# The transposes of gathered rows in a recommendation tower: the first three groups of a tile stand one slot further ahead, those of the first tile at a tenth of the first unit

## The edit

The list of steps alone is changed; the amount of work is the same. The five transposes of tile 0 move from 0.35 to 0.97 of the first unit to 0.1 to 0.55 of it. For every later tile, groups 0 to 2 move into the slot before (0.4 to 1.0 of it; for tile 1, 0.6 to 1.0 of the first unit), and groups 3 and 4 stand at 0.0 to 0.35 of the tile's own slot (0.3 to 1.0 for the last tile).

```diff
-        tr = lambda t: [("T", t, q) for q in range(NT)]
+        tr = lambda t, a=0, b=NT: [("T", t, q) for q in range(a, b)]
...
-                steps += spread((0.0, 1.0, os(0, range(NP))), (0.35, 0.97, tr(0)))
+                steps += spread((0.0, 1.0, os(0, range(NP))), (0.1, 0.55, tr(0)), (0.6, 1.0, tr(1, 0, 3)))
...
-            a = [(0.0, 1.0, os(i, range(cut))), (0.05, 0.8, tr(2 * i - 1)), (r, r + 0.01, [("R", 2 * i - 2)])]
+            a = [(0.0, 1.0, os(i, range(cut))), (0.0, 0.35, tr(2 * i - 1, 3)), (0.4, 1.0, tr(2 * i, 0, 3)), (r, r + 0.01, [("R", 2 * i - 2)])]
...
-            steps += spread((0.0, 1.0, os(i, range(cut, NP))), (0.05, 0.8, tr(2 * i)),
+            steps += spread((0.0, 1.0, os(i, range(cut, NP))), (0.0, 0.35, tr(2 * i, 3)), (0.4, 1.0, tr(2 * i + 1, 0, 3)),
                             (0.3, 0.31, [("R", 2 * i - 1)]), (0.9, 0.91, [("S", 2 * i - 2)]))
...
-        steps += spread((0.0, 1.0, ms(UNITS - 2)), (0.05, 1.0, tr(last)), (0.3, 0.31, [("R", last - 1)]))
+        steps += spread((0.0, 1.0, ms(UNITS - 2)), (0.3, 1.0, tr(last, 3)), (0.3, 0.31, [("R", last - 1)]))
```

## The computation

```python
e = jnp.stack([tbl_f[ids[:, f]] for f in range(27)], axis=1)   # 2048 x 27 x 128
z = einsum('bnd,bmd->bnm', e, e)[:, i, j]                      # i < j: 351 products per sample
h = concatenate([z, dense_ctx], axis=1)                        # 2048 x 367
h = maximum(h @ W_top1 + b_top1, 0)                            # 512
h = maximum(h @ W_top2 + b_top2, 0)                            # 256
y = h @ W_top3                                                 # 2048 x 1
```

## Where the time went without the edit

| what | value |
|---|---|
| median of three runs | 429.66 us |
| the profiled execution, its span | 432.16 us, 430.3 us |
| TensorE matmul busy | 377.0 us (88%), x3232 |
| GpSimd busy | 293.3 us (68%) |
| GpSimd gathers | x272, 1075 ns mean, about 0.30 us of issue ahead of each |
| GpSimd idle until a transpose freed a slot | 7.0 us, 5 times; 1.78 us of it before 59.59 us |
| TensorE's transposes | x272, 43.6 us busy, first at 27.4 us, last at 397.6 us |
| chain that ended last | PE 77%, issue 9%, DMA 6%, POOL 3% |

### Its profile

One profiled execution on the slowest core, in us unless ns is written; L12 is line 12 of the kernel. 1 busy time (PEld: TensorE's weight loads), 2 busy tenths in 40 slices (PEclk: granted clock), 3 DMA queues, 4 the chain that ended last, 5 costly groups with the idle time before them and its releaser, 6 DMA issues.

```text
span 430.3 us, 8386 instructions
## 1 busy us (share of the span) xinstructions
PE 377.0 (88%) x3232; PEld 368.2 (86%) x3232; DVE 207.5 (48%) x458; ACT 195.0 (45%) x433; POOL 293.3 (68%) x280
## 2 busy tenths in 40 slices
PE   0585999978999899998999899989999899979637
PEld 0575999978999899998999899989999899979636
DVE  1798556633548152834457243834467253801102
ACT  2353445444543555345443554445433555345513
POOL 4888768777777777777777777777767776870000
PEclk9999899999999999999999999999999999998969
DMA  8997356444345452534445342635345343413020
GB/s 202 247 237 182 97 130 154 98 109 97 93 102 124 90 119 77 126 98 92 103 99 130 81 109 75 144 80 113 93 95 125 79 105 85 91 51 70 13 47 2
DMA packets 80430, 45.87 MB, mean 107 GB/s; under 512 B 62781, under 2 KB 69301, under 8 KB 80390
## 3 DMA queue, kind: packets, MB, share of 16 engines
q1 hardware_dynamic: 64184, 16.78, 19.1%
q0 software_dynamic: 8704, 17.84, 16.9%
q10 hardware_dynamic: 7502, 10.70, 9.9%
HBM read 38.37 MB, written 6.93 MB: 105 GB/s over the span
## 4 chain that ended last, share of the span: by engine, by line
PE 77%; issue 9%; DMA 6%; POOL 3%; DVE 2%; ACT 1%; SPq 0%; ACTq 0%; POOLq 0%
PE psO L399 32%; PE psG L412 23%; PE psM L418 16%; PE psT L384 6%; DMA big<-in_tbl 5%; POOL E L368 3%; DVE onehot L481 1%; DMA E<-in_tbl,ids_sb 1%; DVE low L467 1%; ACT high L549 1%; SPq L281 0%; ACT hidden L601 0%; DVE Zs L501 0%; DVE Zs L494 0%; ACT big L577 0%
## 5 line engine op out<-in xcount | busy, mean ns | idle before, releaser
L368 POOL DMA_INDIRECT E<-in_tbl,ids_sb x272 | 292.4, 1075 | 94.0 <-issue 82.2
L399 PE MATMUL psO<-onehot,high 125*128 125x256 f32 x704 | 184.1, 296 | 21.6 <-DVE onehot L481 21.6
L481 DVE TENSOR_SCALAR onehot<-index,numberf 125x512 fp32r<-125x512 int32 x352 | 163.7, 504 | 65.3 <-PE psO L399 63.3
L399 PE MATMUL psO<-onehot,low 125*128 125x256 f32 x704 | 175.9, 285 | 0.0
L399 PEld LDWEIGHTS psO<-onehot,high 125*128 125x128 f32 x704 | 135.9, 193 | 23.6 <-DVE onehot L481 23.4
L399 PEld LDWEIGHTS psO<-onehot,low 125*128 125x128 f32 x704 | 136.4, 194 | 0.0
L412 PE MATMUL psG<-big 128*108 128x108 f32 x1024 | 105.0, 263 | 6.3 <-issue 5.5
L412 PEld LDWEIGHTS psG<-big 128*108 128x108 f32 x1024 | 102.3, 174 | 8.8 <-issue 7.7
L590 ACT COPY big<-psG 108x432 f32<-108x432 f32 x128 | 66.4, 518 | 40.6 <-PE psG L412 39.2
L418 PE MATMUL psM<-Zs,W_sb 128*128 128x256 f32 (+2 forms) x336 | 50.4, 298 | 21.6 <-issue 18.7
L562 ACT COPY big<-psT 128x384 f32<-128x384 f32 (+1 forms) x80 | 42.0, 525 | 55.3 <-PE psT L384 54.1
(11 more groups left out here) (20 smaller groups left out, 48.4 us busy)
## 6 DMA issues: line engine op xcount, KB each, us to landing
index<-in_ids_o ACTq DMA_DIRECT2D x40, 256.0 KB
spread_rows<-big SPq DMA_DIRECT2D x62, 84.5 KB
E<-in_tbl,ids_sb POOLq DMA_INDIRECT x272, 2.7
big<-in_tbl SPq DMA_DIRECT2D x6, 448.0 KB
big<-in_tbl SPq DMA_DIRECT2D x4, 560.0 KB
Z<-spread_rows SPq DMA_DIRECT2D x16, 128.0 KB
spread_rows<-big SPq DMA_DIRECT2D x62, 21.1 KB
Z<-spread_rows SPq DMA_DIRECT2D x16, 47.5 KB
```

Source lines behind the costliest of these rows:

```text
L368: pool.indirect_dma_start(E[:, n % ER, :], None, tables[GATHERED[f]], bass.IndirectOffsetOnAxis(ap=ids_sb[:, t, f:f + 1], axis=0),).then_i ...
L399: last = pe.matmul(psO[kk % 2][:, a * UB:(a + 1) * UB], part[:, chunk, :], onehot[n % OR][:, a, :], start=(c == 0 and a == 0 and part is h ...
L481: dve.tensor_scalar(onehot[n % OR][:], index[kk % IR][0:VR, :, :], numbers[:, c:c + 1], None, ALU.is_equal).then_inc(onehot_ready, 1)
```

## On the chip

Slower: a run takes 1.7% more time than it did.

The changed kernel takes 437.66 us (median of four runs, 435.22 to 439.20) against 429.81 us before, measured beside it: a ratio of 1.0174, with a 95% interval of 1.0124 to 1.0225. It is 7.5 us slower by that ratio. The profiled execution has a span of 437.4 us, against 430.3 us.

A forecast was written before the change was run, and what follows sets the result against it. TensorE was taken to bound the kernel from the third unit on, with GpSimd's gathers close behind in the first two. The sum was 8.2 - 2.4 = 5.8 us more, 435.5 us, range 431 to 439 us.

The forecast's parts named there:

- The main cause: Before tile 2's Gram stage, TensorE must wait for eleven features of tile 3, which GpSimd cannot supply sooner; slower, chance 0.77.
- Where the gathers would land: Eleventh gather of tile 3 lands about 99.1 us; tile 2's Gram stage starts near 101 us, 9 to 10 us late.
- The allowance on it: A landing shorter than 4.20 us and less VectorE use while TensorE waits may take 2 us off the Gram stage's lateness.
- The stops in the first unit: They lie ahead of the stop at tile 2's Gram stage and are covered by it; no size given.
- What comes back: A transpose group, about 0.4 us, before the first product of six units fills part of its 1.3 us wait: 2.4 us.
- The transposes taken out of the slot before the last tile: Save little: the chain of tower layers there is as long as the last one, which has no transposes.
- The way to a faster kernel: Gathers run so far ahead that TensorE never waits for them; filled waits alone remain: 427.2 us; faster, chance 0.13.

## Afterwards

### Why the prediction was right in its cause, and where its sum was off

- **The main cause.** The change is slower because in the first two units TensorE, which works in order, now asks for eleven features of tile 3 before the Gram stage of tile 2, and GpSimd can't have them there sooner: it gathers almost without a stop (before the change it waited 2.1 us of the first 120 us for a free slot). Waits for gathered rows rose from 1.5 to 12.2 us, and that Gram stage started at 101.65 instead of 91.33 us. With the gathers of the first two tiles left out, these waits were gone and the same change was 3.9 us faster than the kernel before with the same left out (421.36 against 425.27 us). That shows the supply to be the cause and not the order.
- **Where the gathers would land.** It was worked out that the eleventh gather of tile 3 lands near 99.1 us, 4.2 us after its start, by 1.21 us per gather, and that the Gram stage starts near 101 us. That gather started at 95.41 us, half a microsecond later than this implies, its transposes ran at 99.05 us and the stage started at 101.65 us. The step held, with some luck in the sizes: 1.21 us is the rate of 19 gathers in 23 us alone (16 in 22 us are 1.38 us each), and the eleven took 1.28 us each (81.30 to 95.41 us). TensorE's last stop was for the eighth gather of tile 3, not the eleventh; it came to the last transposes late, at a lower clock.
- **The allowance on it failed.** From the 9 to 10 us, up to 2 us were taken off, for a landing shorter than 4.20 us and for a GpSimd that would run faster while TensorE and VectorE wait. That made the term 8.2 us; it measured 10.3 us. GpSimd started as many gathers as before (16 from 43 to 65 us, 16 to 87 us and 19 to 110 us). The eighth gather of tile 3 landed 3.90 us after its start, but 16 one-hot products behind that stop took 3.11 us, where 16 of them at 62.91 us had taken 1.90 us. A lower clock of TensorE behind its stops was not in the sum.
- **The stops in the first unit are covered by the later one.** Said, and shown: with the transposes of tiles 0 and 1 back in their own places and the rest of the change kept, the kernel took 437.81 us, and the Gram stage of tile 2 started at 101.37 us. Tile 0 moved alone cost 2.8 us (433.51 against 430.69 us) in the kernel before, so the stops are not free, only hidden behind a larger one.
- **What comes back was mis-sized twice, and the errors offset each other.** A transpose group in front of the first product of each unit was to give back 0.4 us in six units, 2.4 us. The wait there fell from 1.3 to 1.0 us, and the stretch from the Gram stage of tile 2 to that of tile 14 became 1.8 us shorter (1.6 us where both kernels left out the gathers of tile 0, 1.5 us where they left out those of tiles 0 and 1). The transposes taken out of the slot before the last tile were said to save little; that slot became 0.9 us shorter (0.9 and 0.8 us in these two pairs). Together that is 2.3 to 2.7 us, near the 2.4 us forecast, by luck. The part behind the Gram stage of tile 15 was 0.5 us shorter too, 30.85 to 30.32 us, but not by the change: in the two pairs it was 0.4 us longer with the change and the same.
- **The sum.** In the traces it is 10.3 - 3.2 = 7.1 us, with those 0.5 us among the 3.2 us, against 8.2 - 2.4 = 5.8 us forecast. The time of 437.66 us lies 2.2 us over the 435.5 us forecast and inside 431 to 439 us. The way to a faster kernel that was named, gathers so far ahead that TensorE never waits for them, did occur, but only with two tiles' gathers left out, where those of tile 2 began at 36.65 us.
- **Open.** A deeper ring was not tried. A later start of the new places, once GpSimd is ahead, was not tried either.

### What to carry to other kernels

Moving a consumer forward in an in-order list cost nothing here in the steady state, where it only shifts a phase, and was paid once, where the shift begins: the producer has to be ahead by as much there. Before such a move, find in the trace how long the producer stands waiting for a free buffer in that stretch. Here GpSimd waited 2.1 us of the first 120 us, and TensorE's waits for its rows rose by 10.7 us.

### What the runs showed of the hardware that was not expected

**The clock fell behind TensorE's stops.** Of the 10.3 us by which the Gram stage of tile 2 is late, the waits explain 10.7 - 5.9 = 4.8 us (for gathers up, for one-hot operands down), and the 11 transposes moved ahead of it some 1.2 us at 0.11 us each. The other 4 us are neither a wait in the trace nor more work: up to there TensorE is busy 5.4 us longer (72.07 against 66.67 us), of which the transposes are 1.2 us, and the granted clock is 0.93 instead of 0.98. The stretches of the changed kernel around the last stop show it (us; busy us and instructions of TensorE, its weight loads, VectorE, ScalarE and GpSimd; granted clock; DMA share; GB/s):

```profile
85.00:91.50 6.50, 6.50 (x59) 6.50 (x58) 4.96 (x10) 2.29 (x7) 4.97 (x5) 1.00 0.48 96
91.50:95.50 4.00, 1.72 (x16) 1.52 (x14) 1.92 (x4) 0.53 (x2) 3.04 (x4) 1.00 0.74 155
95.50:101.65 6.15, 5.37 (x32) 5.19 (x32) 2.79 (x7) 2.21 (x6) 4.66 (x5) 0.72 0.30 83
```

and single matmuls of it, before the stop 0.12 us apart, and behind it 0.21 us apart, which is the lower of the two levels, 1.2 and 2.4 GHz:

```profile
92.81 0.28 PE L399 MATMUL psO<-onehot,high 125*128 125x256 f32 x1
92.93 0.28 PE L399 MATMUL psO<-onehot,low 125*128 125x256 f32 x1
...
97.34 0.41 PE L399 MATMUL psO<-onehot,high 125*128 125x256 f32 x1
97.56 0.41 PE L399 MATMUL psO<-onehot,low 125*128 125x256 f32 x1
```

The engine stood 2.28 us for a gather, and the clock fell about a microsecond after it had gone on; from 99.88 us the matmuls are 0.12 us apart again. The Trainium skill, page "TensorE: Matmul & The Clock Gate", section "What's actually happening", says that the throttled state is the default and that activity releases it; the trace agrees, with 1.00 in the busy 6.5 us ahead of the stop and 0.72 behind it. With the gathers of the first two tiles left out there were no stops for gathers in the changed kernel, the clock up to the Gram stage of tile 2 was 1.00 with and without the change, and the busy times differed by 0.4 us (66.28 and 65.88 us). No run changed the clock alone, so that the whole 4 us are the clock's is not shown.

**One gather of 3.5 us.** The median gather takes 0.95 us on GpSimd, but one in the second unit took 3.52 us, as long as a run of eight one-hot operands on VectorE:

```profile
67.94 3.25 DVE L481 TENSOR_SCALAR onehot<-index,numberf 125x512 fp32r<-125x512 int32 x8
68.09 3.52 POOL L368 DMA_INDIRECT E<-in_tbl,ids_sb  x1 [0.30 <-issue]
```

The kernel before has such a pair too, 3.13 us beside a run of 3.56 us. The Trainium skill, page "SBUF — State Buffer", section "SBUF: two separate sides", says that while VectorE runs an instruction in a two-port mode, GpSimd is locked out of a port pair that the two share and cannot write the descriptors of its transfers. The two ends, 71.61 us for the gather and 71.19 us for the run, would fit that, but a gather inside another run of eight in the kernel before was not held up:

```profile
372.11 4.15 DVE L481 TENSOR_SCALAR onehot<-index,numberf 125x512 fp32r<-125x512 int32 x8 [0.29 <-PE psO L399]
373.02 0.94 POOL L368 DMA_INDIRECT E<-in_tbl,ids_sb  x1 [0.30 <-issue]
```

So a run of one-hot operands beside it does not explain the long gather by itself, and no run here kept VectorE idle: the cause stays open.
